# Conditioned transformer block on one core: a reordered preparation, and the projection's third tile in four column groups

### Which function is being tuned?

```python
U, _ = qr(P)                                    # P: 288 x 64
R = expm(skew(silu(cond) @ W.T + b))            # one 64 x 64 rotation per sequence
z = x @ U;  x = x + (z @ R - z) @ U.T
mod = silu(cond) @ ada_w.T + ada_b              # shift, scale, gate for attention and for the MLP
h = rmsnorm(x) * (1 + scale_msa) + shift_msa
q, k, v = split(h @ qkv_w.T + qkv_b)            # 16 heads of 18
o = softmax(rmsnorm(q) * 18**-0.5 @ rmsnorm(k).T) @ v
x = x + tanh(gate_msa) * (o @ proj_w.T + proj_b)
h2 = rmsnorm(x) * (1 + scale_mlp) + shift_mlp
x = x + tanh(gate_mlp) * (gelu(h2 @ fc1_w.T + fc1_b) @ fc2_w.T + fc2_b)
```

### Which lines change?

In the preparation, the five small VectorE operations on the norm gains (`setup`) move from step 8 to step 14; the modulation's nine matmuls, done in one step at 46 and at 53, are spread over three steps from 43 and 51; the ends of the inversion have fewer filler matmuls, another order of two products, and `rotation` is taken one at a time between the VectorE links. In the first attention slots, the basis matmuls and their evacuations sit elsewhere and eight filler matmuls go. In every attention slot the third projection tile is made as four column groups of 64 tokens each (48 matmuls of 64 columns instead of 12 of 256), x is added by four VectorE operations on 32 partitions, and this tile goes to DRAM in an array of its own without the repeats; the MLP's load reads it four times.

```diff
-VALUES, EXPM, MODULATION, SETUP = (6, 12), 21, (46, 53), 8
+VALUES, EXPM, MODULATION, SETUP = (6, 12), 21, (43, 51), 14
...
@@ preparation, VectorE
+            nc.vector.memset(keep["U"][:], 0.0)
...
-                elif late + k < UNITS + CH:
-                    rotation(late + k - UNITS)
+                elif late + k == UNITS:
+                    rotation(0)
...
-            for c in range(late + 6 - UNITS, CH):
-                rotation(c)
             dve.wait_ge(inv_pe, 8)
...
-            link(nc.vector.memset(keep["U"][:], 0.0))
+            rotation(1)
             dve.wait_ge(inv_pe, 10)
...
+            rotation(2)
+            rotation(3)
@@ preparation, TensorE
-                for k in range(KT):
-                    for g in range(3):
-                        mm = nc.tensor.matmul(MISC[B * g:B * g + B, 0:N], sT[:, k], adaw[:, k, 3 * r + g],
-                                              start=(k == 0), stop=(k == 2), skip_group_check=True)
-                mm.then_inc(mod_mm, 1)
+                for g in range(3):
+                    mm = nc.tensor.matmul(MISC[B * g:B * g + B, 0:N], sT[:, k], adaw[:, k, 3 * r + g],
+                                          start=(k == 0), stop=(k == 2), skip_group_check=True)
+                if k == 2:
+                    mm.then_inc(mod_mm, 1)
...
-                    if s == MODULATION[r]:
-                        modulation(r)
-                    if s == MODULATION[r] + 3:
+                    if 0 <= s - MODULATION[r] < KT:
+                        modulation(r, s - MODULATION[r])
+                    if s == MODULATION[r] + 5:
                         modulation_turned(r)
...
                 if k > 3:
-                    busy()
+                    busy(2)
             pe.wait_ge(pt_in, 16)
             pe.wait_ge(inv_sb, 8)
-            nc.tensor.matmul(GA[0][0:D, 0:N], Wq[:], PT[:], start=True, stop=True)
             for k in range(KT):
                 mm = nc.tensor.matmul(XW[0:CR, D * k:D * k + D], PT[:, CR * k:CR * k + CR], Wq[:], start=True, stop=True)
             inv.inc(mm)
-            busy()
+            nc.tensor.matmul(GA[0][0:D, 0:N], Wq[:], PT[:], start=True, stop=True).then_inc(uta_mm, 1)
...
-            pe.wait_ge(et_sb, CH)
             basis(0)
@@ attention, SyncE
-                sp.dma_start(dram["x2"][s].rearrange("o r k t -> (o r) k t"), x2s[p][:]).then_inc(x2_out[p], 16)
+                sp.dma_start(dram["x2"][s].rearrange("o r k t -> (o r) k t"), x2s[p][:, 0:2]).then_inc(x2_out[p], 16)
+
+            def store_rest(m):
+                if m is None:
+                    return
+                p, s = m[1] % 2, bass.ds(number(m), 1)
+                sp.wait_ge(x2_sb, at(m, 3, 3))
+                sp.dma_start(dram["x2r"][s].rearrange("o r (q t) -> o q r t", q=4), x2s[p][:, 2, 0:TQ]).then_inc(x2_out[p], 16)
...
                 spread(batch(-1))
+                store_rest(batch(-2))
@@ attention, ScalarE: basis(8), basis(10), then basis(12), basis(14) each come earlier in slot -1
@@ attention, VectorE
+                gate = vector(keep["gate"], m, 2 * GT, k)
+                if k < 2:
+                    ins = nc.vector.scalar_tensor_tensor(x2s[q][:, k], rb[f"pj{k}"][:, 0:T], gate, x1k[q][:, k], ALU.mult, ALU.add)
+                else:
+                    for c in range(4):
+                        r = slice(REST * c, REST * c + REST)
+                        ins = nc.vector.scalar_tensor_tensor(x2s[q][r, 2, 0:TQ], rb["pj2"][r, 0:TQ], gate[r], x1k[q][r, 2, TQ * c:TQ * c + TQ],
+                                                             ALU.mult, ALU.add)
+                ins.then_inc(x2_sb, 1)
@@ attention, TensorE
-                    mm = nc.tensor.matmul(o[:, 0:T], w[:, g, c], x[:, g], start=(n == 0), stop=(n == 11))
+                    if k < 2:
+                        mm = nc.tensor.matmul(o[:, 0:T], w[:, g, c], x[:, g], start=(n == 0), stop=(n == 11))
+                    else:
+                        for q in range(4):
+                            mm = nc.tensor.matmul(o[REST * q:REST * q + REST, 0:TQ], w[:, g, 2 * R:2 * R + REST], x[:, g, TQ * q:TQ * q + TQ],
+                                                  start=(n == 0), stop=(n == 11), skip_group_check=True)
...
                 if fixed(centre, -2):
-                    for _ in range(8):
-                        nc.tensor.matmul(OP[:, 0:128], keep["ones"][:], keep["ones"][:], start=True, stop=True)
-                qkv(batch(2), 0, 0, centre)
-                if fixed(centre, -2):
                     for q in range(12, 16):
                         basis(q)
+                qkv(batch(2), 0, 0, centre)
@@ load_pair
-    sp.dma_start(xp[:], dram["x2"][bass.ds(number(m) * 2, 2)].rearrange("b r k t -> r k b t")).then_inc(landed, 16)
+    sp.dma_start(xp[:, 0:2], dram["x2"][bass.ds(number(m) * 2, 2)].rearrange("b r k t -> r k b t")).then_inc(landed, 16)
+    for q in range(4):
+        sp.dma_start(xp[REST * q:REST * (q + 1), 2], dram["x2r"][bass.ds(number(m) * 2, 2)].rearrange("b r t -> r b t")).then_inc(landed, 16)
```

More of the change, by code:

```diff
@@ L165, in prepare @@
         w_high, w_scaled, w_low = sem("w_high"), sem("w_scaled"), sem("w_low")
-        inv_pe, inv_sb, inv_act, g_mm = [sem(n) for n in ("inv_pe", "inv_sb", "inv_act", "g_mm")]
+        inv_pe, inv_sb, inv_act, uta_mm, g_mm = [sem(n) for n in ("inv_pe", "inv_sb", "inv_act", "uta_mm", "g_mm")]
         g_act, g_dve, ready = keep["g_act"], keep["g_dve"], keep["ready"]
@@ L372, in on_scalar @@
                 for r in range(2):
-                    if s == MODULATION[r] + 1:
+                    if s == MODULATION[r] + 3:
                         modulation(r)
@@ L383, in on_scalar @@
                 nc.scalar.activation(XT[(k + 1) % 2][:], GA[0][0:D, 0:D], ACT.Copy).then_inc(inv_act, 1)
-            act.wait_ge(inv_pe, 8)
+            act.wait_ge(uta_mm, 1)
             nc.scalar.activation(Uta[:], GA[0][0:D, 0:N], ACT.Copy).then_inc(inv_act, 1)
@@ L512, in on_vector @@
                 for r in range(2):
-                    if s == MODULATION[r] + 4:
+                    if s == MODULATION[r] + 6:
                         modulation(r)
@@ L625, in values, with modulation @@
                     mm.then_inc(v_mm, 1)
-            def modulation(r):
-                if r == 0:
+            def modulation(r, k):
+                if k == 0 and r == 0:
                     pe.wait_ge(ada_in, 16)
-                else:
+                elif k == 0:
                     pe.wait_ge(mod_sb, 1)
-                for k in range(KT):
-                    for g in range(3):
-                        mm = nc.tensor.matmul(MISC[B * g:B * g + B, 0:N], sT[:, k], adaw[:, k, 3 * r + g],
-                                              start=(k == 0), stop=(k == 2), skip_group_check=True)
-                mm.then_inc(mod_mm, 1)
+                for g in range(3):
[3 more added lines that the diff above has]
+                    mm.then_inc(mod_mm, 1)
             def modulation_turned(r):
@@ L714, in basis @@
             def basis(q):
+                if q % 4 == 0:
+                    pe.wait_ge(et_sb, q // 4 + 1)
                 if q >= 4:
@@ L788, in sem @@
             return sems.enter_context(nc.semaphore(name))
-        TH = T // 2
+        TH, TQ = T // 2, T // 4
         xs = [keep["xs"][:, p] for p in range(2)]
@@ L910, in store @@
                 sp.wait_ge(x2_sb, at(m, 3, 3))
-                sp.dma_start(dram["x2"][s].rearrange("o r k t -> (o r) k t"), x2s[p][:]).then_inc(x2_out[p], 16)
+                sp.dma_start(dram["x2"][s].rearrange("o r k t -> (o r) k t"), x2s[p][:, 0:2]).then_inc(x2_out[p], 16)
[5 more added lines that the diff above has]
+                sp.dma_start(dram["x2r"][s].rearrange("o r (q t) -> o q r t", q=4), x2s[p][:, 2, 0:TQ]).then_inc(x2_out[p], 16)
             for p in range(2):
-                sp.sem_inc(x2_out[p], 16)
+                sp.sem_inc(x2_out[p], 32)
             def body(batch, centre):
@@ L918, in body @@
                     for p in range(2):
-                        sp.wait_ge(x2_out[p], 32)
+                        sp.wait_ge(x2_out[p], 64)
                     load_pair(sp, dram, (None, 0), keep["xp"], keep["xf"], pair_in)
@@ L1065, in body @@
                 squares(batch(1), 1)
+                if fixed(centre, -1):
+                    basis(8)
+                    basis(10)
                 exponential(batch(-1), 3)
@@ L1093, in body @@
                 if fixed(centre, -1):
-                    basis(8)
-                    basis(10)
+                    basis(12)
+                    basis(14)
                 high_halves(batch(0), 1)
@@ L1098, in body @@
                 head_squares(batch(1), 0)
-                if fixed(centre, -1):
-                    basis(12)
-                    basis(14)
                 exponential(batch(0), 1)
@@ L1287, in x2_tile @@
                     dve.wait_ge(keep_in[q], uses(m, 16, 16))
-                    dve.wait_ge(x2_out[q], uses(m, 16, 16))
```

(28 more changed lines are left out.)

### Where does the old version spend its time?

How to read it: one execution, slowest core, us unless ns; L and a number is a source line. 1 busy time by engine, 2 the same in 40 slices (tenths; PEclk the granted TensorE clock), 3 DMA queues, 4 the chain that set the end, 5 groups by cost and what they waited for, 6 DMA issues and landing times.

```text
span 1337.4 us, 33646 instructions
## 1 busy us (share of the span) xinstructions
PE 1258.3 (94%) x11871; PEld 719.0 (54%) x11871; DVE 1029.1 (77%) x2358; ACT 885.6 (66%) x1760; POOL 302.6 (23%) x342
## 2 busy tenths in 40 slices
PE   6999868999999999999999999799999999999997
PEld 5788634555555555555555555444444444444443
DVE  3598467898989999899998999577667676666763
ACT  3488237687877878778787787755655655555562
POOL 3188311121111122111122121101212112121121
PEclk8699988999999999999999999999999999999999
DMA  7432102223132232322223121221121111211111
GB/s 163 126 101 76 31 30 66 96 80 117 59 115 82 91 103 71 115 82 92 98 76 116 66 91 66 82 67 45 45 86 45 44 43 43 77 53 43 43 45 36
DMA packets 71033, 100.44 MB, mean 75 GB/s; under 512 B 20152, under 2 KB 48984, under 8 KB 70872
## 3 DMA queue, kind: packets, MB, share of 16 engines
q1 hardware_dynamic: 70968, 99.57, 24.0%
HBM read 57.06 MB, written 23.07 MB: 60 GB/s over the span
## 4 chain that ended last, share of the span: by engine, by line
PE 81%; DVE 7%; issue 3%; DMA 3%; ACT 3%; SPq 1%; POOL 0%; DVEq 0%; POOLq 0%; ACTq 0%
PE scores L1835 17%; PE ring L1423 9%; PE ring L1476 8%; PE heads_out L1464 8%; PE scores L1848 7%; PE heads_out L1848 7%; PE scores L1452 5%; PE ring L1436 5%; PE scores L612 3%; PE ring L1861 2%; PE ring L1405 2%; PE ring L1393 2%; PE scores L649 1%; DVE x2s L1290 1%; DMA gk<-kg_in 1%
## 5 line engine op out<-in xcount | busy, mean ns | idle before, releaser
L971 ACT ACTIVATE pt<-scores 128x1024 f32<-128x1024 f32 x256 | 263.4, 1031 | 144.2 <-PE scores L1452 142.7
L1652 ACT ACTIVATE g<-scores,b1s 128x512 f32<-128x512 f32 x144 | 98.5, 686 | 124.9 <-PE scores L1835 124.3
L1423 PE MATMUL ring<-wh,hha 128*128 128x432 f16 x384 | 135.0, 352 | 29.7 <-DVE hha L1174 29.1
L1765 DVE CAST gh<-g 128x512 f16<-128x512 f32 x144 | 70.5, 490 | 114.6 <-ACT g L1652 114.1
L1835 PE MATMUL scores<-hh,wh 128*128 128x512 f16 x432 | 151.5, 381 | 3.0 <-DVE hh L1755 2.4
L1464 PE MATMUL heads_out<-pt,va 128*32 128x256 f32 x2048 | 137.5, 386 | 2.4 <-ACT OT L980 2.4
L1767 DVE TENSOR_TENSOR pt<-g,gh 128x512 f16<-128x512 f32 x144 | 115.7, 804 | 4.9
L1835 PE MATMUL scores<-hh,wl 128*128 128x512 f16 x288 | 109.8, 381 | 0.0
L1835 PE MATMUL scores<-hl,wh 128*128 128x512 f16 x288 | 109.8, 381 | 0.0
L1476 PE MATMUL ring<-oh,wh 128*128 128x256 f16 x384 | 106.0, 276 | 0.2 <-DVE ol L1280 0.2
L1476 PE MATMUL ring<-oh,wl 128*128 128x256 f16 x384 | 105.1, 274 | 0.0
(11 more groups left out here) (270 smaller groups left out, 3136.0 us busy)
## 6 DMA issues: line engine op xcount, KB each, us to landing
recs<-recs_d SPq DMA_DIRECT2D x128, 128.0 KB, 2.7
xs<-x_in SPq DMA_DIRECT2D x32, 384.0 KB, 3.2
x1k<-x SPq DMA_DIRECT2D x32, 384.0 KB, 2.9
x_d<-x2s SPq DMA_DIRECT2D x32, 384.0 KB, 2.4
y_out<-ys SPq DMA_DIRECT2D x32, 256.0 KB, 2.8
Gb<-G SPq DMA_DIRECT2D x64, 96.0 KB, 3.0
xp<-x_d SPq DMA_DIRECT2D x8, 768.0 KB, 4.8
pt<-x_d SPq DMA_DIRECT2D x8, 768.0 KB, 4.5
```

The costliest lines, as they stand in the source:

```text
L971: nc.scalar.activation(pt[hp % 4][:].rearrange("p e k t -> p (e k t)"), SP[hp % 2][:].rearrange("p e n -> p (e n)"), ACT.Exp).then_inc(p_s ...
L1423: mm = nc.tensor.matmul(o[:, 0:432], x[p][:, k, 128 * t:128 * t + 128], w[:, k, c], start=(n == 0), stop=(n == 6))
L1652: nc.scalar.activation(g[j % 3][:], H1[j % 3][:], ACT.Gelu_apprx_tanh, bias=b1[:, j:j + 1], scale=1.0 / WS).then_inc(g_sb, 1)
L1765: nc.vector.tensor_copy(gh[:, j], g[j % 3][:]).then_inc(gh_sb, 1)
```

### What were the times without the change?

| what | value |
|---|---|
| measured, median of 3 (lowest to highest) | 1335.1 us (1334.62 to 1337.68) |
| the profiled execution's own time, its span | 1339.08 us, 1337.4 us |
| busy share of the span: TensorE, VectorE, ScalarE, GpSimd | 94%, 77%, 66%, 23% |
| granted TensorE clock (1.00 is 2.4 GHz): 10-20, 20-29, 29-40, 40-60, 60-100 us | 1.00, 0.80, 0.50, 0.60, 1.00 |
| granted clock, 300-880 us; 930-1337 us | 0.99; 0.99 |
| one projection tile (L1476), 12 matmuls in a row on the chain | 1.43 us |
| one slot of the attention stage near 600 us (start of `turn` to the next) | 21.08 us |
| VectorE scalar_tensor_tensor on 128x32 f32 (L1234), mean | 182 ns |
| the same on 128x256 with a per-sequence scalar (L1290), mean; start to start back to back | 478 ns; 0.40 us |
| MLP matmuls of one 32-column weight tile in four column groups, 128 columns each (L1861), four from start to start | 0.055 us |

### What happened to the run time?

Run time went up by 1.9%.

The changed kernel takes 1361.55 us (1353.1 to 1363.84), the kernel before 1334.86 us (1332.98 to 1337.68): a ratio of 1.0187, with a 95% interval of 1.0138 to 1.0235. It became slower, outside the forecast range. Of its four executions three took 1359.86 to 1363.84 us at a mean granted clock of 0.967 to 0.969, and one 1353.1 us at 0.979.

The account below looks back on a forecast made before the run. The prediction saw the preparation bound by its chain through the column steps and attention slots by VectorE, for which TensorE waits. Terms of -18, +12 and -0.5 us made about -6: 1330 us, between 1319 and 1343.

Parts of the forecast that it names:

- the shorter matmuls save nothing: Attention slot: third tile's matmuls shrink from 1.43 to at most 0.7 us, off the path since TensorE already waits.
- the four operations lengthen every slot: Attention slots: one 0.40 us x2 operation becomes four of about 0.2, 0.4 us more ahead of stk; 31 slots, +12 us.
- The preparation's gain: Preparation: -18 us from an earlier step 19, fewer fillers, split rotations and moved basis matmuls; spread modulation nearly nothing.
- The wait for the gains: Preparation, step 8: VectorE's 6.7 us wait for the gain load; with its operations at step 14, steps 8 to 19 need about 18 us, not 34.
- the start of step 19: Preparation, first skew operation: starts near 43.7 us instead of 56.41, 12.7 us earlier.
- The round trip of the values through DRAM: Preparation, ahead of step 19: takes 9.5 us, and would now begin near 34 us.
- The wait was put at 3 us: Preparation: step 19 waits about 3 us for the values' round trip through DRAM.
- the strongest way to the other side: Preparation: step 19's new wait drops the TensorE clock, ten steps cost 1.2 us more each, and the kernel takes 1341 us.
- the end of the preparation: Preparation's end: fewer fillers and split rotations after the loop give about 2.6 us.
- the moved basis matmuls: First attention slots: basis matmuls moved ahead of the first qkv give about 3 us.
- the last projection: In the MLP: the last projection gives 0.5 us back.

### Why was the prediction wrong?

The main cause of the slowdown is on VectorE. The addition of x to the third tile went from one operation of 128x256 (0.40 us of VectorE) to four of 32x64 (1.19 us), in a row of VectorE work that ends in stk, the input of the transposes for which TensorE waits. The steady attention slot grew from 21.07 to 21.89 us, and 31 slots times 0.8 are 25 us (an estimate from the slots). With the four operations made one (which adds the x of the first 64 tokens to all four groups), and all else of the change kept, the slot was 20.87 us and the kernel took 1320.69 us, ratio 0.9879 to the kernel before; the changed kernel's is 1.0187. A slot 0.20 us shorter than before makes 6 us over 31 slots, and the kernel was 6.7 us faster than with the preparation changed alone (1327.34 us). A second cause came on top: in six of 21 slots TensorE's granted clock fell, for which the forecast had no term.

Point by point:

- **That the shorter matmuls save nothing was right.** The prediction said that TensorE already waits for VectorE right behind the third projection tile. With the old twelve matmuls back and the four VectorE operations kept, the steady slot stayed at 21.88 us. What the column groups saved came back as a wait: 0.59 us for hha, the input of the qkv matmuls, became 1.58.

- **That the four operations lengthen every slot was right, but this term was mis-sized: 0.4 us forecast, 0.8 measured.** The forecast had four operations of about 0.2 us each, a figure near the length (182 ns) of an operation with half the columns. That it is also what one of 64 columns costs was luck: such an operation lasts 0.28 us, and takes 0.19 (as a single 128x64 operation) only because it overlaps its neighbour. About 0.2 each is also what four cost when they begin at the same partition: 0.76 us on all 128 partitions, 0.77 us on partitions 0 to 31. On partitions 0, 32, 64 and 96 in turn they cost 1.19. So the extra 0.79 us (1.19 for 0.40) is 0.37 for the small operations' fixed time and 0.42 for four changes of the start partition, three among the four and one to the stk operation that begins at partition 0 again: 0.10 us each. At such a change an operation starts only when the one ahead has ended; the four stand 0.29 us apart, and each lasts 0.28.
  The Trainium skill states this rule in "VectorE: DVE Perf Modes", section "Two Vector instructions with no wait between them": an instruction whose start quadrant (a group of 32 partitions) differs from the one last read or written in that memory is held until every earlier Vector instruction has finished. This case's traces agree: 0.42 us more with three held starts inside the four and one behind them, and 0.77 us in all when none is held, as all begin at partition 0.
  The trace of the kernel before shows it too. Two `rotation` operations in a row, on partitions 0 to 63 and 64 to 127, took 0.85 us for 0.42 each, while two x2 operations on the same partitions took 0.88 us for 0.48 each.

```profile
144.16 0.85 DVE L463 SCALAR_TENSOR_TENSOR pt<-XY 64x256 f32<-64x256 f32 x2
```

- **The granted clock in the attention stage was not in the prediction at all.** It spoke of the clock only for step 19 of the preparation, where the skew values are first taken. But the longer idle time of TensorE at the end of a slot (1.6 us, then 1.1 us, with 1.3 us of matmuls between) was followed in six of 21 slots by a clock below 1.00, and such a slot took 23.2 to 23.5 us instead of 21.89: 8.8 us in all. These slots come at regular distances, 89 us and then 23 us (they start at 384.8, 473.8, 497.0, 586.2, 675.2 and 698.4 us). In the changed kernel's timeline one matmul goes from 0.35 to 0.56 us right behind the two waits, and the stretch behind them has a granted clock of 0.71:

```profile
384.82 1.88 PE L1452 MATMUL ring<-id,stk 128*128 128x128 f16 x16 [1.10 <-DVE stk L1266]
386.50 0.56 PE L1439 MATMUL ring<-wh,hha 128*128 128x432 f16 x1
```
```profile
384.82:390.00 5.18, 5.17 (x45) 3.62 (x47) 3.08 (x7) 1.02 (x2) 0.00 (x0) 0.71 0.69 223
```

  With the old matmuls back (waits of 0.6 and 1.1 us) no slot was long, and the kernel took 1349.95 us: ratio 1.0102 (1.0053 to 1.015) against 1.0187 (1.0138 to 1.0235). With the column groups kept and one VectorE operation in place of four (1.58 us and then no wait listed) none was long either, so the column groups by themselves don't bring the clock down. The saving on TensorE, off the path as it was, did harm: it added idle time ahead of a second wait. This rests on the slots of one trace each; the intervals of the two ratios overlap slightly. The Trainium skill, "TensorE: Matmul & The Clock Gate", section "What's actually happening", names two levels, 1.2 and 2.4 GHz, and says that activity releases the throttle; in this case's trace the matmuls of 0.56 us start 0.36 us apart and those of 0.35 us 0.18 apart, which agrees with two levels, one twice the other. Which slots fall, and why at these distances, was not settled: with waits of 1.7 and 0.7 us (four operations on partitions 0 to 31) nine of 22 were long, more than with 1.6 and 1.1.

- **The preparation's gain was over-sized: 18 us forecast, 8.3 measured** with the preparation changed alone (1327.34 us, ratio 0.9931). The wait for the gains did vanish. Two terms failed. First, the start of step 19, which takes the first skew values, was forecast 12.7 us earlier and came 10.8 us earlier (45.59 us, before 56.41). The round trip of the values through DRAM was right (9.5 us forecast, 36.12 to 45.59 us measured), but not its start. The values go out in two halves through one queue, and the second half's write was issued only when the first half's had landed and its read-back was issued: at 36.12 us, while the values were ready at 33.57. The forecast took the time from a trace in which the halves were 9 us apart and never met. The wait was put at 3 us and was 6.42, for the steps ahead of it also ended earlier (39.17 us) than forecast. Second, the strongest way to the other side, that this wait lowers the clock as the old one did, came true: 0.50 from 46 to 60 us, with four steps of 2.8 us and one of 2.35 instead of 1.6. It had been priced at 12 us, for ten slow steps. It took about 5: of 10.8 us gained at step 19, 5.9 were left at step 42. In the changed kernel's trace the end of the preparation brought 2.2 us where 2.6 were forecast, and the moved basis matmuls 3.4 by the first `turn`, the transposes of the first sequence (forecast 3).
  These make 11.5 us by the first `turn`, more than the 8.3 of the kernel's time, and the end of the preparation is no fixed amount. In the trace of the preparation changed alone the first copy of G (the basis for all sequences) came only 5.8 us earlier, and the clock was 0.50 again from 131.8 to 138.6 us. In a trace with the old preparation and the changed projection it was 0.50 from 138 to 162 us, and G came 7.7 us later than in the trace of the kernel before. Why it fell there in some executions is open.

- **The sum**, by differences of measured medians: the preparation alone -8.3; with the four VectorE operations and the new store and loads on top, but the old matmuls, +22.6 (1327.34 to 1349.95 us); with the column groups too, which brought the falls of the clock, +11.6 (to 1361.55 us). That is +25.9; measured +26.7, and the other 0.8 is the difference between the two medians of the kernel before (1334.86 and 1335.65 us). Forecast were -18, +12 and nothing, with 0.5 given back by the last projection: about -6. The two forecast signs were right and all three sizes wrong, in the same direction.

### What carries over to other kernels?

Splitting a VectorE operation by partition groups costs more than the fixed time of the extra operations: each change of the start partition costs the overlap with its neighbour too, here 0.10 us, also for the next operation behind the group. When TensorE waits for another engine, taking work from it yields nothing and can lower its clock, as it did here; look at how long its waits become, and whether a second follows shortly. When a stall is removed from a chain, look up what was hidden behind it: here a DRAM round trip in two halves through one queue, which had fitted only because the stall spaced them.

### What did the hardware show that was not expected?

- Four VectorE operations of 32x64 fill 0.77 us on one start partition and 1.19 us on four different ones, with nothing else changed in their shape.
- The granted clock fell in slots where TensorE stood idle for 1.6 us and 1.1 us, with 1.3 us of matmuls between; it did not with 0.6 and 1.1 us, nor with 1.58 us and no wait behind it. It did fall with 1.7 and 0.7 us.
- After the 6.4 us wait at step 19 TensorE was busy 13.1 of 14 us and yet ran at 0.50 all that time, as before after the 6.7 us stall (busy 10.5 of 11 us from 29 to 40 us, at 0.50).
- The granted clock at the end of the preparation differs between traces of the same preparation: 1.00 in one, and 0.50 from 138 to 162 us in the other, with TensorE busy 23.4 of these 24 us. The first copy of G came at 153.21 and 160.86 us.
